# Expert rows scattered to token order, with copied gate weights and an fp16 token list

### What does this kernel compute?

```python
def _L0_ffn_ref(x, Ins_tk, gate_w, expert_w, expert_b, gamma_w, beta_w, rmod_w):
    ...
    probs = jax.nn.softmax(logits.astype(jnp.float32), axis=-1)
    rw, sel = jax.lax.top_k(probs, TOP_K)
    combine = jnp.sum(jax.nn.one_hot(sel, E, dtype=rw.dtype) * rw[..., None], axis=1)
    gam = jnp.mean(ins @ gamma_w.T, axis=0)
    bet = jnp.einsum('nh,ehd->ed', ins, beta_w) / N_I
    eo = jnp.einsum('nl,eld->end', xf, expert_w) + expert_b[:, None, :]
    mod = gam[:, None, None] * eo + bet[:, None, :]
    out = jnp.einsum('ne,end->nd', combine, mod)
    return out.reshape(Bx, Cx, OUT_LEN)
...
x = x + _L0_ffn_ref(_layernorm(x, axis=-1)[None], ...)[0]    # x: 2500 x 512
```

### Which lines change?

The expert results are now kept in three buffers, and GpSimd scatters each tile's rows by an index list `home` to the place of their token and rank (rank 0 rows first, then rank 1 rows, then spare rows for padding), six tiles after the gather it issued. The tail loads contiguous tiles of 128 rows on SyncE's queue, in the same queue as the stores of the output. ScalarE copies the transposed gate weights, into two buffers in turn. The one-hot matrices are fp16, the token column is joined by a column that marks a filled slot, and the two ranks are listed apart; the column list (`ecol`, which expert's weights a tile uses) is computed between the one-hot blocks, and `home` in eight small steps after the first tile's `e_lo`.

```diff
@@ -222,15 +222,17 @@
             T, o = (xf[:, :, :, :], 0) if c < 20 else (umf, 20) if c < 28 else (gf4, 28)
             return T[:, c - o:c - o + n, 1, :] if n > 1 else T[:, c - o, 1, :]
 
-        rt = fts[:, 0:16 * NX].rearrange("p (a b) -> p a b", b=NX)
-        cgw = fts[:, 16 * NX:16 * NX + 2 * NT].rearrange("p (a b) -> p a b", a=2)
-        oi = fts[:, 16 * NX + 2 * NT:16 * NX + 4 * NT + NSL].bitcast(I32)
-        slot, toks = oi[:, 0:2 * NT].rearrange("p (a b) -> p a b", a=2), oi[:, 2 * NT:2 * NT + NSL]
+        rt = fts[:, 0:15 * NX].rearrange("p (a b) -> p a b", b=NX)
+        cgw = fts[:, 15 * NX:15 * NX + 2 * NT].rearrange("p (a b) -> p a b", a=2)
+        oi = fts[:, 15 * NX + 2 * NT:15 * NX + 2 * NT + 2 * NSL].bitcast(I32)
+        toks, home = oi[:, 0:NSL], oi[:, NSL:2 * NSL]
 
         tf = tbl[:, :, :].rearrange("p a b -> p (a b)").bitcast(F32)
-        cT = tf[:, 0:4 * P]
-        oh_p = Wraw[:, :, :].rearrange("p a (b c) -> p a b c", c=P)
-        oh_t = tf[:, 4 * P:4 * P + 8 * NSL].rearrange("p (a b c) -> p a b c", a=2, b=4)
+        cT = (tf[:, 0:4 * P], tf[:, 4 * P:8 * P])
+        oh_p = Wraw[:, :, :].rearrange("p a b -> p (a b)")[:, 0:4 * P].bitcast(F16).rearrange("p (a b c) -> p a b c", a=2, b=4)
+        eo = (Wraw[:, 0, :], Wraw[:, 1, :], tf[:, 4 * P:4 * P + D])
+        oh_t = tf[:, 4 * P:4 * P + 8 * NSL].bitcast(F16).rearrange("p (a b w c) -> p a b w c", a=2, b=4, w=2)
+        listed = psb[6][:, 0:4 * NSL].rearrange("p (j w c) -> p j w c", j=2, w=2)
 
         bf = brd[:, :, :].rearrange("p a b -> p (a b)")
         nr = NT * NX
@@ -310,8 +312,7 @@
             return row_sem(0, i % 4), 16 * (TURNS[i % 4] + i // 4 + 1)
 
         def y_row(i):
-            j, g = (1, i % 8) if i % 8 < GB else (0, GB - 1)
-            return row_sem(j, g), 16 * (TURNS[g] + i // 8 + 1)
+            return sem(f"ld{i % 8}"), 16 * (i // 8 + 2)
 
         S = sem
         XO = (0, 4, 5, 1, 2, 3, 6, 7)
@@ -452,7 +453,7 @@
 
             def load_x(e):
                 sp.dma_start(raw_x(KC * e, KC),
-                             w_all[WX + e].rearrange("(k p) n -> p k n", p=P)).then_inc(S(f"x_raw{e}"), 16)
+                             w_all[WX + e].rearrange("(k p) n -> p k n", p=P)).then_inc(S(f"ld{e}"), 16)
 
             for e in XO[:2]:
                 load_x(e)
@@ -468,13 +469,23 @@
             sp.wait_ge(S("f_st0"), 16 * 3)
             sp.wait_ge(S("f_st1"), 16 * 2)
             load_x(XO[7])
-            y_t = hh_d[0:NSL * P, :].rearrange("(p t) d -> t p d", p=P)
-            for i in range(NSL):
-                sp.wait_ge(S("e_cp"), i + 1)
-                sp.dma_start(y_t[i], Wraw[:, i % 2, :]).then_inc(S(f"y_out{i % 2}"), 16)
+
+            def load_rows(i):
+                r = (i % 2 * NT + i // 2) * P
+                sp.dma_start(G[:, i % 8, :], hh_d[r:r + P, :]).then_inc(y_row(i)[0], 16)
+
+            for u in range(3):
+                sp.wait_ge(S(f"y_out{u}"), 16 * ((NSL + 2 - u) // 3))
+            for i in range(8):
+                load_rows(i)
             for i in range(NT):
                 rows = min(P, N - i * P)
+                if i + 4 < NT:
+                    sp.wait_ge(S("y_add"), 2 * i + 1)
+                    load_rows(2 * i + 8)
                 sp.wait_ge(S("y_add"), 2 * i + 2)
+                if i + 4 < NT:
+                    load_rows(2 * i + 9)
                 sp.dma_start(out[i * P:i * P + rows, :], acc[0:rows, i * D:(i + 1) * D]).then_inc(S("out_ok"), 16)
             sp.wait_ge(S("out_ok"), 16 * NT)
 
@@ -517,7 +528,7 @@
             ch(pool.memset(id8[:], 0.0))
             pool.affine_select(out=id8[:], in_=id8[:], compare_op=ALU.not_equal, fill=1.0, base=0,
                                pattern=[[1, NX], [-1, NX]], channel_multiplier=0).then_inc(S("k_tri"), 1)
-            pool.iota(tokn[:], pattern=[[P, NT]], base=0, channel_multiplier=1,
+            pool.iota(tokn[:], pattern=[[P, NT]], base=-(NPAD // 2), channel_multiplier=1,
                       allow_small_or_imprecise_dtypes=True).then_inc(S("k_tokn"), 1)
             power(2)
             power(3)
@@ -564,19 +575,20 @@
             pool.wait_ge(S("f_st0"), 16 * 3)
             pool.wait_ge(S("f_st1"), 16 * 2)
             pool.wait_ge(S("toks"), 1)
-            for i in range(NSL):
-                wait(pool, "e_tr", i - 3)
-                pool.indirect_dma_start(
-                    out=HS[:, i % 4, :], out_offset=None, in_=xn_d,
-                    in_offset=bass.IndirectOffsetOnAxis(ap=toks[:, i:i + 1], axis=0)).then_inc(token_row(i)[0], 16)
-
-            for u in range(2):
-                pool.wait_ge(S(f"y_out{u}"), 16 * ((NSL + 1 - u) // 2))
-            for i in range(2 * NT):
-                wait(pool, "y_add", i - 7)
-                pool.indirect_dma_start(
-                    out=G[:, i % 8, :], out_offset=None, in_=hh_d,
-                    in_offset=bass.IndirectOffsetOnAxis(ap=slot[:, i % 2, i // 2:i // 2 + 1], axis=0)).then_inc(y_row(i)[0], 16)
+            for n in range(NSL + 6):
+                if n < NSL:
+                    wait(pool, "e_tr", n - 3)
+                    pool.indirect_dma_start(
+                        out=HS[:, n % 4, :], out_offset=None, in_=xn_d,
+                        in_offset=bass.IndirectOffsetOnAxis(ap=toks[:, n:n + 1], axis=0)).then_inc(token_row(n)[0], 16)
+                if n >= 6:
+                    i = n - 6
+                    if i == 0:
+                        pool.wait_ge(S("home"), 1)
+                    pool.wait_ge(S("e_cp"), i + 1)
+                    pool.indirect_dma_start(
+                        out=hh_d, out_offset=bass.IndirectOffsetOnAxis(ap=home[:, i:i + 1], axis=0),
+                        in_=eo[i % 3], in_offset=None).then_inc(S(f"y_out{i % 3}"), 16)
 
         @block.scalar
         def _(act):
@@ -703,7 +715,7 @@
 
             def hi_x(n):
                 c = KC * XO[n // KC] + n % KC
-                act.wait_ge(S(f"x_raw{c // KC}"), 16)
+                act.wait_ge(S(f"ld{c // KC}"), 16)
                 act.activation(We[:, c, 0, :], raw_x(c), ACT.Copy).then_inc(S("w_hi"), 1)
 
             def gate_out(g):
@@ -745,6 +757,15 @@
                 act.wait_ge(S("e_tr"), i + 1)
                 wait(act, "e_pe", i - 1)
                 act.activation(sph[:, i % 2, :], psb[4 + i % 2][:], ACT.Copy).then_inc(S("e_hi"), 1)
+
+            for g in range(NT // 4):
+                act.wait_ge(S("f_c1"), g + 1)
+                if g == 1:
+                    for u in range(3):
+                        act.wait_ge(S(f"y_out{u}"), 16 * ((NSL + 2 - u) // 3))
+                if g >= 2:
+                    act.wait_ge(S("f_bp"), 4 * (g - 1))
+                act.activation(cT[g % 2][0:NX, :], psb[7][0:NX, :], ACT.Copy).then_inc(S("f_ct"), 1)
 
         @block.tensor
         def _(pe):
@@ -954,7 +975,10 @@
 
             for n in range(2 * NT):
                 pe.wait_ge(S("oh"), n + 1)
-                a = pe.matmul(psb[6][:, 0:NSL], oh_p[:, n // 4 % 2, n % 4, :], oh_t[:, n // 4 % 2, n % 4, :], start=(n == 0), stop=(n == 2 * NT - 1))
+                j = n // NT
+                a = pe.matmul(listed[:, j].rearrange("p w c -> p (w c)"), oh_p[:, n // 4 % 2, n % 4, :],
+                              oh_t[:, n // 4 % 2, n % 4].rearrange("p w c -> p (w c)"), start=n == 0, stop=n % NT == NT - 1,
+                              skip_group_check=True)
                 a.then_inc(S("oh_pe"), 1)
             pe.wait_ge(S("e_col"), 1)
 
@@ -983,17 +1007,22 @@
 
             pe.wait_ge(S("e_cp"), NSL)
             pe.wait_ge(S("f_c"), 1)
-            for g in range(NT // 4):
-                if g:
-                    pe.wait_ge(S("f_ct"), g)
+
+            def c_tr(g):
+                wait(pe, "f_ct", g)
                 for j in range(4):
                     a = pe.transpose(psb[7][0:NX, j * P:(j + 1) * P], by_t(r_c)[:, 4 * g + j, :], ident[:])
                 a.then_inc(S("f_c1"), 1)
+
+            c_tr(0)
+            for g in range(NT // 4):
                 pe.wait_ge(S("f_ct"), g + 1)
+                if g + 1 < NT // 4:
+                    c_tr(g + 1)
                 for i in range(4 * g, 4 * g + 4):
                     if i >= HB:
                         pe.wait_ge(S("f_ba"), i - HB + 1)
-                    pe.matmul(psb[i % HB][:], cT[0:NX, (i % 4) * P:(i % 4 + 1) * P], br[0:NX, :],
+                    pe.matmul(psb[i % HB][:], cT[g % 2][0:NX, (i % 4) * P:(i % 4 + 1) * P], br[0:NX, :],
                               start=True, stop=True).then_inc(S("f_bp"), 1)
 
         @block.vector
@@ -1423,12 +1452,23 @@
                 ch(dve.tensor_tensor(r_tmp, r_m, r_pos, ALU.mult))
                 ch(dve.tensor_reduce(posf[:, j, :], r_tmp.rearrange("p (e t) -> p t e", e=NX), AX.X, ALU.add))
 
+            ec = r_tmp[0:1, 0:NSL]
+
+            def expert_of_tile(m):
+                if m == 0:
+                    dve.memset(ec, 0.0).then_inc(S("e_cnt"), 1)
+                elif m < NX:
```

(45 more changed lines are left out.)

### What does the profiler show before the change?

One profiled execution on the slowest core, in us unless ns is written; L12 is line 12 of the kernel. 1 busy time (PEld: TensorE's weight loads), 2 busy tenths in 40 slices (PEclk: granted clock), 3 DMA queues, 4 the chain that ended last, 5 costly groups with the idle time before them and its releaser, 6 DMA issues.

```text
span 2220.2 us, 29355 instructions
## 1 busy us (share of the span) xinstructions
PE 2018.4 (91%) x9304; PEld 1571.9 (71%) x9304; DVE 1779.3 (80%) x3576; ACT 731.1 (33%) x1022; POOL 1347.4 (61%) x1198
## 2 busy tenths in 40 slices
PE   5999899999999999999999778988789998549985
PEld 4878777777778888888888556666667777448861
DVE  5698988998888888888888788777799997884447
ACT  3200000000003333333333266666577775521110
POOL 1006777777717777777777778777887773002225
PEclk9999999999999999999999989999989999769995
DMA  5533322222127887787778887766667775434547
GB/s 208 182 105 120 109 93 92 87 82 85 54 70 229 249 242 240 232 251 242 226 252 242 227 228 244 233 206 209 190 208 209 222 222 113 159 112 152 166 144 248
DMA packets 176080, 398.51 MB, mean 179 GB/s; under 512 B 35752, under 2 KB 36136, under 8 KB 175928
## 3 DMA queue, kind: packets, MB, share of 16 engines
q0 software_dynamic: 77216, 218.64, 35.6%
q1 hardware_dynamic: 98712, 178.00, 22.6%
HBM read 283.99 MB, written 112.53 MB: 179 GB/s over the span
## 4 chain that ended last, share of the span: by engine, by line
PE 73%; DVE 15%; POOL 3%; issue 3%; DMA 3%; ACT 1%; DVEq 1%; SPq 0%; ACTq 0%; POOLq 0%
PE ps L753 17%; PE ps L755 17%; PE ps L754 17%; PE ps L783 6%; PE ps L784 6%; PE ps L775 5%; DVE Gr L1149 2%; POOL G L556 2%; PE ps L841 1%; DVE HS L1140 1%; DVE G L1072 1%; DVE xTl L1149 1%; POOL xb L556 1%; DVE acc L1155 1%; PE ps L965 1%
## 5 line engine op out<-in xcount | busy, mean ns | idle before, releaser
L753 PE MATMUL ps<-Wh,xTh 128*128 128x512 f32 x1600 | 642.3, 401 | 15.9 <-DVE Wl L345 9.6
L755 PE MATMUL ps<-Wh,xTl 128*128 128x512 f32 x1600 | 628.6, 393 | 0.0
L754 PE MATMUL ps<-Wl,xTh 128*128 128x512 f32 x1600 | 628.5, 393 | 0.0
L556 POOL DMA_INDIRECT G<-h_heads,tbl x366 | 459.3, 1255 | 207.7 <-issue 118.0
L531 POOL DMA_INDIRECT table_scratch<-msg x333 | 331.6, 996 | 220.9 <-DVE msg L1079 119.6
L600 ACT ACTIVATE spp<-G 128x1024 fp32r<-128x1024 f32 x232 | 245.4, 1059 | 425.7 <-PE ps L784 228.8
L753 PEld LDWEIGHTS ps<-Wh,xTh 128*128 128x128 f32 x1600 | 302.8, 189 | 85.6 <-DVE Wl L345 10.4
L755 PEld LDWEIGHTS ps<-Wh,xTl 128*128 128x128 f32 x1600 | 302.4, 189 | 65.7
L754 PEld LDWEIGHTS ps<-Wl,xTh 128*128 128x128 f32 x1600 | 302.8, 189 | 62.9
L1140 DVE TENSOR_TENSOR HS<-ps,brd 128x512 f32<-128x512 f32 x320 | 220.3, 688 | 156.2 <-PE ps L755 145.8
L1155 DVE TENSOR_TENSOR acc<-ps,acc 128x512 f32 x372 | 254.4, 684 | 70.1 <-PE ps L784 61.0
(11 more groups left out here) (280 smaller groups left out, 2986.9 us busy)
## 6 DMA issues: line engine op xcount, KB each, us to landing
h_heads<-HS SPq DMA_DIRECT2D x160, 256.0 KB, 2.0
h_tails<-HS SPq DMA_DIRECT2D x160, 256.0 KB, 3.7
Wraw<-in_w_all SPq DMA_DIRECT2D x84, 256.0 KB, 4.0
xb<-xn_scratch SPq DMA_DIRECT2D x60, 256.0 KB, 4.5
h_heads<-Wraw SPq DMA_DIRECT2D x47, 256.0 KB, 2.0
xb<-in_betw SPq DMA_DIRECT2D x32, 256.0 KB, 4.3
G<-h_heads,tbl POOLq DMA_INDIRECT x366, 4.5
table_scratch<-msg POOLq DMA_INDIRECT x333
```

The costliest lines, as they stand in the source:

```text
L556: pool.indirect_dma_start(out=raw(st)[:, j, :], out_offset=None, in_=hh_d if st < SH else ht_d, in_offset=bass.IndirectOffsetOnAxis(ap=tbl ...
L753: a = pe.matmul(ps, lh(k), rh(k), start=first and k == 0, stop=False)
L754: a = pe.matmul(ps, lh(k), rl(k), start=False, stop=False)
L755: a = pe.matmul(ps, ll(k), rh(k), start=False, stop=k == KC - 1)
```

### What were the times without the change?

| what | us |
|---|---|
| time, median of 3 | 2226.07 |
| the profiled execution, its own time | 2221.97 |
| its span | 2220.2 |
| token list written (L1449 starts) | 1988.49 |
| first expert matmul starts | 2000.29 |
| last expert tile's copy (L1472) starts | 2151.40 |
| first gather of the tail starts on GpSimd (L577) | 2154.38 |
| first weighted addition of the tail (L1492) starts | 2157.82 |
| bias matmuls after a copy start, by group of four tiles | 2169.75, 2181.55, 2193.35, 2205.16 |
| last two weighted additions (L1492 x2) start, and take | 2214.70, 1.61 |

### Faster or slower?

Run time went down by 0.91%.

The changed kernel takes 2206.53 us (median of 4 runs, 2202.34 to 2207.75) against 2225.9 us (now the median of 4 runs): 19.4 us less, a ratio of 0.9909 with a 95% interval of 0.9893 to 0.9924. Its profiled execution took 2207.67 us, with a span of 2205.8 us.

A forecast was written before the change was run, and what follows sets the result against it. The prediction took the experts as bound by TensorE at an unchanged pace, with the work before and behind them wholly on the path. It summed 5.5 - 0.5 + 12 = 17 us saved, giving 2209 us, range 2202 to 2215.

The forecast's parts named there:

- Ahead of the experts: Before the first expert matmul: fp16 removes nearly all VectorE waits, the column list leaves the path; matmul 5.5 us earlier.
- The steps that compute the scatter's index list: Between token list and experts: the eight steps for `home` fall under the first tile's matmuls.
- The last scatter and the first load: Behind the experts, up to the first addition: as long as the last store and first gather, perhaps 0.5 us more.
- the copy and the wait: Tail, each group of four tiles: copy of 0.67 us and wait of 2.16 us go away, up to 2.8 us.
- GpSimd's gathers to have paced only the first group: Tail, first group of four tiles: GpSimd's gathers paced it, so about 1 us more goes away there.
- The DMA engines, busy for 0.89 of the time at 272 GB/s: Tail: DMA engines already busy, bytes unchanged, plain loads a little cheaper; 9.4 us a group, 12 us saved over the tail.
- The rival, that the scatters land late: Expert tiles: scatters land later than 9.6 us, each tile waits 0.5 us; costs 24 us, gives 2233 us; chance of slower 0.03.

### Why was the prediction right in its sum, and where it was not?

The forecast was 2209 us, 17 us less than before; 2206.53 us was measured, 19.4 us less. Of the 20.4 us that the stages of the two profiled executions show, 6.7 lie ahead of the last expert tile's copy and 13.6 in the tail. **The main cause is that the tail had two limits of nearly the same height, and the change takes away both at once: its additions fall from 58.5 to 45.0 us.** VectorE lost time once in every four tiles, to the copy of the gate weights and to the wait for the bias matmuls behind it (0.67 and 2.16 us), which made its additions last 58.5 us. GpSimd was taken from end to end at the same time: its 40 gathers took 53.5 us, about 1.03 us each and 0.30 between. With the copy moved to ScalarE alone the additions lasted 55.1 us and the kernel's time did not change measurably (2224.96 us, interval 0.9979 to 1.0007). With the scatter and the plain loads but the copy on VectorE they lasted 56.2 us, and the tail from the last expert tile's copy to the end was 1.6 us shorter than before. With both they lasted 45.0 us, VectorE's own pace of 2.24 us a tile, and the tail is 13.6 us shorter. Point by point:

- Ahead of the experts, fp16 was to take away the waits for the one-hot products and the column list was no longer to stand behind the token list, so that the first expert matmul would come 5.5 us earlier. Right in kind, and too small: the two stretches ahead of that matmul are 7.4 us shorter. With these two parts alone the stretch from the first one-hot matrix to the last expert tile's copy was 7.1 us shorter and the kernel took 2217.98 us, interval 0.9950 to 0.9976. The column list's new place is 3.1 us of the 7.4: with it alone put back, the first expert matmul came that much later. The other 4.3 us came with fp16 and the token list's other steps; the traces show where: waits of 2.7 us between blocks are gone, and the one ahead of the list fell from 2.04 to 0.59 us. The steps that compute the scatter's index list were to fall under the first tile's matmuls, and did: VectorE ran them from 1998.57 to 2000.51 us, and that tile's copy came at 2003.89.
- The last scatter and the first load were to take 0.5 us more than the last store and the first gather. In the two profiled executions they take the same, 6.39 against 6.42 us from the last tile's copy to the first weighted addition. But this stretch took 7.3 us in another kernel with scatter and plain loads and 8.9 us in one with store and gathers as before, so a difference of 0.5 us is neither shown nor ruled out.
- In the tail, the copy and the wait were to go away, up to 2.8 us a group of four tiles, and GpSimd's gathers to have paced only the first group, for about 1 us. **This is the step that failed.** The copy and the wait did cost 2.8 us a group, as their return showed (56.2 us of additions). But the gathers cost 2.2 us in the first group, and they were not out of the way after it: with the copy on ScalarE and the gathers kept, the additions became only 3.4 us shorter, as GpSimd held them up then. The sum came out because the change removes the gathers too, which the forecast had not counted as a limit of the later groups; this part of its hit is luck.
- The DMA engines, busy for 0.89 of the time at 272 GB/s, were to allow only 9.4 us a group, 12 us over the tail. Mis-sized. They carried 400 GB/s in the first full stretch after, and a group takes 8.97 us, VectorE's four times 2.24. The tail's additions became 13.5 us shorter, not 12. The busy share of 0.89 had looked like a ceiling and was none. The Trainium skill, DMA: Bandwidth & Descriptors, "Where 436 GB/s comes from", puts the fabric's ceiling at 435 GB/s and the limit of HBM, for each of the two cores on a stack, at about 358 GB/s, and says that for transfers between HBM and SBUF it is the second that binds. Here, with one core running, 400 GB/s over 9 us lies above that limit and below the first; the measurement decides.
- The rival, that the scatters land late and every expert tile waits for its buffer, did not happen: scatters landed in 2.9 to 3.0 us by the median, and 46 tiles took 146.73 us against 146.74.

A rival for the gathers' cost is that gathered rows load the DMA engines more than plain ones. With all forty tiles of the changed kernel's tail gathered by GpSimd, from the same consecutive rows, the additions took 54.0 us and the kernel 2215.85 us. With one of each token tile's two row tiles gathered and the other loaded plainly, the token tiles followed each other at VectorE's 2.24 us and the kernel took 2205.64 us. So a general slowness of gathered rows is not what cost; it was that GpSimd had no pause left. At the length that most gathers have, 0.95 us with 0.30 behind it, forty take 49.7 us (an estimate); the other 2.9 us of the 52.6 measured are longer gathers, and whose time these are is open. The Trainium skill, DMA: Bandwidth & Descriptors, "Issuing engines are not separate DMA queues", says that DMAs from any engine run on the same DMA engines, and that issuing from several engines saves only the time of issue, usually small beside the DMA itself. That the engines are the same ones no run here shows by itself. That the time of issue is small does not hold for these gathers: 1.3 us of issue moves 256 KB, which at the 400 GB/s measured here would take 0.66 us (an estimate), and moving the gathers off GpSimd took the additions from 54.0 to 45.0 us; the measurement decides.

Still open: why single gathers take up to 1.46 us where most take 0.95 (eleven to fourteen of forty took over 1.0 us where they followed each other without a pause, and none of the sixteen that came after a pause of 1.0 us or more); and what the scatter alone is worth, as no kernel without it can load contiguous tiles.

### What carries over to other kernels?

Before crediting a gain to one wait, compute what every other engine of that stage needs on its own: count its instructions times their duration and pause, and compare the lengths. Here VectorE's 58.5 us hid GpSimd's 53.5 us, so in the profiled tails either repair alone gave 3 us or less and both together 13.6. When an irregular access can be paid under a stage that has room on GpSimd, as the scatter under TensorE-bound experts, the next stage gets plain loads that cost that engine nothing.

### What did the runs show of the hardware?

- In the tail, an indirect gather of 128 rows of 2 KB held GpSimd for 0.94 to 1.46 us with 0.30 us before the next, also when the rows were consecutive (average 1.02 us over forty, 52.6 us in all). After pauses of 1.0 us or more, each of sixteen took 0.94 us. The same tile as a plain load on SyncE's queue left GpSimd idle (0.00 us busy in 9).
- A DMA share of 0.89 at 272 GB/s was no limit. With plain loads the same bytes went at 400 GB/s over 9 us, where the profile gives a share of 1.06; the share alone doesn't tell how much more fits in.
- A block of four one-hot products cost TensorE 0.49 us in fp16 with 94 columns, and VectorE no longer waited for it between blocks. In fp32 with 47 columns, twenty products took 8.84 us of TensorE, 1.77 us for four. The granted clock was 0.50 in both.
- Under the experts, 41 gathers in 144 us became 41 gathers and 45 scatters; GpSimd's busy time there rose from 38.1 to 84.2 us, and TensorE's pace did not change (46 tiles in 146.74 and 146.73 us).
